# First norms by all-ones products, logarithm, exponential and a Newton step, with the conditioning layer done first

### Which function is being tuned?

```python
cq, wq = int8_like(c), ternary(w_proj)        # ternary: scaled by the mean of |w|, rounded to -1, 0, 1
scale, shift = split(cq @ wq + b_proj)
x = x * rsqrt(mean(x*x) + 1e-6) * rms_weight * (1 + scale) + shift

def ada_rmsnorm(x, time_emb, weight, w1, b1, w2, b2):
    h = silu(time_emb @ w1 + b1)
    scale, shift = split(h @ w2 + b2)
    return x * rsqrt(mean(x*x) + 1e-5) * weight * (1 + scale) + shift

nx = ada_rmsnorm(x, cond, w_norm1, t1_...)
q, k, v = rope(nx @ wq + bq), rope(nx @ wk + bk), nx @ wv + bv
x = x + softmax(q @ k.T / sqrt(32)) @ v @ wo + bo        # 16 heads
nx = ada_rmsnorm(x, cond, w_norm2, t2_...)
out = x + (gelu(nx @ w_gate) * (nx @ w_up)) @ w_down     # 512 tokens, 512 features, 2048 hidden
```

### What was edited?

The conditioning network's first-layer weights are loaded ahead of w_proj, and the layer is TensorE's first work; its exponential stands between ScalarE's second and third pass over w_proj. The embedding is multiplied quarter by quarter as the masks come. The sums of squares are made by products with a 128 x 128 tile of ones, so every partition holds them; ScalarE takes logarithm, exponential and a square on halves of the whole tile, and VectorE makes one Newton step, giving the negated inverse root (the scale factors of the embedding are negated to match). ScalarE's split of the second-layer weights moves behind the squares of the second norm, three of its four passes behind the second root.

```diff
             sp.dma_start(cond_all[:, :], w["cond"].to_broadcast([P, D])).then_inc(cond_in, 16)
+            sp.dma_start(mods_w[:, 0:KT, :], w["t1"][:, 0:KT, :]).then_inc(t1_in[0], 16)
             for k in range(KT):
                 sp.dma_start(wp[:, k, :], w["w_proj"][k]).then_inc(wp_in[k], 16)
-            sp.dma_start(mods_w[:, 0:KT, :], w["t1"][:, 0:KT, :]).then_inc(t1_in[0], 16)
...
-            inverse(0)
             pool.wait_ge(emb_done, 1)
             nc.gpsimd.memset(v[:, :, :, HD:2 * HD], 1.0).then_inc(memory_set, 1)
-            inverse(1)
...
-            def sum_squares(i, ps):
-
-                pe.wait_ge(folded, (KT - 1) * (i + 1))
-                for t in range(TT):
-                    mm = nc.tensor.matmul(ps[:, t:t + 1], x2T[:, 0, t * P:(t + 1) * P], ones[:, 0:1], start=True, stop=True)
-                mm.then_inc(ssq_done, 1)
+            def squares_on_all(i, ks):
+
+                for k in ks:
+                    pe.wait_ge(squared, i * KT + k + 1)
+                    mm = nc.tensor.matmul(bank[4 + i], ones[:, :], x2T[:, k, :], start=(k == 0), stop=(k == KT - 1))
+                if k == KT - 1:
+                    mm.then_inc(sums_set, 1)
+
+            def embedding(ps, ks):
+
+                for k in ks:
+                    pe.wait_ge(tern_done, 2 * k + 2)
+                    for m in range(2 * KT):
+                        for n, (weights, vector) in enumerate(((above, cint16), (below, ncint16))):
+                            mm = nc.tensor.matmul(ps[:, m:m + 1], weights[:, k, m * P:(m + 1) * P], vector[:, k:k + 1],
+                                                  start=(k + m + n == 0), stop=(k == KT - 1 and m == 2 * KT - 1 and n == 1))
+                if k == KT - 1:
+                    mm.then_inc(emb_done, 1)
 
             def broadcast(i, ps):
 
                 pe.wait_ge(ident_in, 32)
-                pe.wait_ge(inv_set, i + 1)
+                pe.wait_ge(inv_set, 1)
                 for t in range(TT):
                     mm = nc.tensor.matmul(ps[:, t * P:(t + 1) * P], inv[:, i, t:t + 1].to_broadcast([P, P]), ident32[:, :], start=True, stop=True)
                 mm.then_inc(bcast_done, 1)
 
+            pe.wait_ge(vecs_in, 16)
+            pe.wait_ge(t1_in[0], 16)
+            mlp_layer(0, 0, bank[0], range(KT)).then_inc(mlp1, 1)
             pe.wait_ge(ones_set, 1)
             for k in range(KT):
                 pe.wait_ge(abs_done, k + 1)
                 mm = nc.tensor.matmul(bank[5][:, 0:1], ones[:, :], absum[:, k:k + 1], start=(k == 0), stop=(k == KT - 1))
             mm.then_inc(abs_summed, 1)
-            pe.wait_ge(vecs_in, 16)
-            pe.wait_ge(t1_in[0], 16)
-            mlp_layer(0, 0, bank[0], range(KT - 1))
             pe.wait_ge(cond_step, 5)
-            pe.wait_ge(tern_done, 2 * KT)
-            layer(bank[2], 0, range(2 * KT), [(lambda k, m: above[:, k, m * P:(m + 1) * P], cint16),
-                                              (lambda k, m: below[:, k, m * P:(m + 1) * P], ncint16)]).then_inc(emb_done, 1)
-            sum_squares(0, bank[3])
-            mlp_layer(0, 0, bank[0], [KT - 1], KT - 1).then_inc(mlp1, 1)
-            broadcast(0, bank[4])
+            embedding(bank[2], [0])
+            squares_on_all(0, range(KT))
+            embedding(bank[2], range(1, KT))
             pe.wait_ge(t1_in[1], 16)
             pe.wait_ge(silu_done, 1)
-            mlp_layer(0, 1, bank[1], range(T1_WHOLE))
-            sum_squares(1, bank[3])
+            mlp_layer(0, 1, bank[1], range(T1_WHOLE - 1))
+            squares_on_all(1, range(KT))
+            mlp_layer(0, 1, bank[1], [T1_WHOLE - 1], T1_WHOLE - 1)
             pe.wait_ge(t1_lo, KT)
             pe.wait_ge(z_split, 2)
             layer(bank[1], T1_WHOLE, range(2 * KT - T1_WHOLE),
                   [(lambda k, m, p=p: t1_split[:, p, k, m * P:(m + 1) * P], z16[:, q, :]) for p, q in PARTS]).then_inc(mlp2, 1)
-            broadcast(1, bank[5])
...
+            nc.scalar.preload_act_table_set("natural_log_exp_and_others")
+
+            def exponential(i):
+                act.wait_ge(z_set, i + 1)
+                nc.scalar.activation(ez[:, i, :], z[:, i, :], ACT.Exp, scale=-1.0).then_inc(z_exp, 1)
+
             for k in range(KT):
+                if k == 2:
+                    exponential(0)
                 act.wait_ge(wp_in[k], 16)
                 nc.scalar.activation(above[:, k, :], wp[:, k, :], ACT.Abs, accum_out=absum[:, k:k + 1]).then_inc(abs_done, 1)
...
             squares(0, xT, lambda k: act.wait_ge(x_in, 16))
 
-            act.wait_ge(t1_in[1], 16)
-            for k in range(KT):
+            def roots(i):
+                act.wait_ge(sums_set, i + 1)
+                act.wait_ge(half_set, 3)
+                if i:
+                    act.wait_ge(inv_neg_set, 2)
+                for c in range(2):
+                    part = slice(c * S // 2, (c + 1) * S // 2)
+                    nc.scalar.activation(root[:, part], bank[4 + i][:, part], ACT.Ln, bias=eps_x[:, i:i + 1]).then_inc(log_set, 1)
+                for c in range(2):
+                    part = slice(c * S // 2, (c + 1) * S // 2)
+                    act.wait_ge(log_set, 2 * i + c + 1)
+                    nc.scalar.activation(root[:, part], root[:, part], ACT.Exp, scale=-0.5).then_inc(root_set, 1)
+                for c in range(2):
+                    part = slice(c * S // 2, (c + 1) * S // 2)
+                    act.wait_ge(root_set, 2 * i + c + 1)
+                    nc.scalar.activation(root_sq[:, part], root[:, part], ACT.Square, scale=0.5 ** 0.5).then_inc(root_squared, 1)
+
+            def t1_high(k):
                 nc.scalar.activation(t1_split[:, 0, k, :], t1_w2[:, k, :], ACT.Copy, scale=W_SCALE).then_inc(t1_hi, 1)
-                if k == 0:
-                    exponential(0)
+
+            roots(0)
             act.wait_ge(emb_step, 5)
             squares(1, xT, lambda k: act.wait_ge(scaled, k + 1), bias=emb[:, KT:2 * KT])
+            act.wait_ge(t1_in[1], 16)
+            t1_high(0)
+            roots(1)
+            for k in range(1, KT):
+                t1_high(k)
             high(1)
             high(0)
             act.wait_ge(mod_step, 3)
...
+            nc.scalar.preload_act_table_set("gelu_and_others")
...
+            dve.wait_ge(mlp1, 1)
+            nc.vector.tensor_tensor(z[:, 0, :], bank[0][:, 0:KT], vec("t1_b1"), ALU.add).then_inc(z_set, 1)
+            silu(0)
+            dve.wait_ge(silu_done, 1)
+            nc.vector.tensor_copy(z16[:, 0, :], z[:, 0, :]).then_inc(z_split, 1)
+            dve.wait_ge(z_split, 1)
+            nc.vector.tensor_tensor(z16[:, 1, :], z[:, 0, :], z16[:, 0, :], ALU.subtract).then_inc(z_split, 1)
             dve.wait_ge(abs_summed, 1)
...
-            for k in range(1, KT):
-                fold(0, k)
...
-            nc.vector.tensor_scalar(emb[:, 0:KT], emb[:, 0:KT], 1.0, SQRT_D, ALU.add, ALU.mult).then_inc(emb_step, 1)
+            nc.vector.tensor_scalar(emb[:, 0:KT], emb[:, 0:KT], 1.0, -SQRT_D, ALU.add, ALU.mult).then_inc(emb_step, 1)
             dve.wait_ge(emb_step, 6)
             nc.vector.tensor_tensor(emb[:, 0:KT], emb[:, 0:KT], vec("rms_weight"), ALU.mult).then_inc(emb_step, 1)
             dve.wait_ge(emb_step, 7)
-            token_sums(0, [(bank[3][:, 0:TT], TT)], 1e-6)
-
-            dve.wait_ge(mlp1, 1)
-            nc.vector.tensor_tensor(z[:, 0, :], bank[0][:, 0:KT], vec("t1_b1"), ALU.add).then_inc(z_set, 1)
-            t1_low(0)
-            silu(0)
-            dve.wait_ge(silu_done, 1)
-            nc.vector.tensor_copy(z16[:, 0, :], z[:, 0, :]).then_inc(z_split, 1)
-            dve.wait_ge(z_split, 1)
-            nc.vector.tensor_tensor(z16[:, 1, :], z[:, 0, :], z16[:, 0, :], ALU.subtract).then_inc(z_split, 1)
-            dve.wait_ge(bcast_done, 1)
+
+            def negative_inverse(i):
+
+                for c in range(2):
+                    part = slice(c * S // 2, (c + 1) * S // 2)
+                    dve.wait_ge(root_squared, 2 * i + c + 1)
+                    nc.vector.scalar_tensor_tensor(out=root_sq[:, part], in0=bank[4 + i][:, part], scalar=(1e-6, 1e-5)[i] * D, in1=root_sq[:, part],
+                                                   op0=ALU.add, op1=ALU.mult).then_inc(newton, 1)
+                for c in range(2):
+                    part = slice(c * S // 2, (c + 1) * S // 2)
+                    dve.wait_ge(newton, 2 * i + c + 1)
+                    nc.vector.scalar_tensor_tensor(out=inv_neg[:, part], in0=root_sq[:, part], scalar=1.5, in1=root[:, part],
+                                                   op0=ALU.subtract, op1=ALU.mult).then_inc(inv_neg_set, 1)
+
+            negative_inverse(0)
+            dve.wait_ge(inv_neg_set, 2)
             for k in range(KT):
-                nc.vector.scalar_tensor_tensor(out=xT[:, k, :], in0=xT[:, k, :], scalar=emb[:, k:k + 1], in1=bank[4],
+                nc.vector.scalar_tensor_tensor(out=xT[:, k, :], in0=xT[:, k, :], scalar=emb[:, k:k + 1], in1=inv_neg[:, :],
```

(57 more changed lines are left out.)

### Where does the old version spend its time?

One profiled execution on the slowest core, in us unless ns is written; L12 is line 12 of the kernel. 1 busy time (PEld: TensorE's weight loads), 2 busy tenths in 40 slices (PEclk: granted clock), 3 DMA queues, 4 the chain that ended last, 5 costly groups with the idle time before them and its releaser, 6 DMA issues.

```text
span 304.8 us, 3806 instructions; the slowest of 8 cores (302.6 to 304.9 us)
## 1 busy us (share of the span) xinstructions
PE 275.5 (90%) x1420; PEld 134.5 (44%) x1420; DVE 181.5 (60%) x284; ACT 142.5 (47%) x226; POOL 12.4 (4%) x26
## 2 busy tenths in 40 slices
PE   0379959999999998999998898999999999999995
PEld 0279933446445443222323453444444444444442
DVE  0195979897999578862427769973525343431113
ACT  1624756543416475768877715651515151421110
POOL 0002100000000002010100020000000000000000
PEclk9999999998799999999999899999999999999999
DMA  3999998199920050004904132196000000000003
GB/s 103 340 342 337 333 312 249 34 121 121 121 32 9 19 206 0 19 0 117 313 3 156 52 110 97 25 335 260 4 1 0 0 2 0 0 2 0 0 0 138
DMA packets 8272, 32.86 MB, mean 108 GB/s; under 512 B 1184, under 2 KB 4896, under 8 KB 6176
## 3 DMA queue, kind: packets, MB, share of 16 engines
q1 hardware_dynamic: 8256, 32.64, 38.0%
HBM read 27.92 MB, written 1.05 MB: 95 GB/s over the span
## 4 chain that ended last, share of the span: by engine, by line
PE 72%; DVE 11%; DMA 7%; ACT 5%; issue 2%; SPq 2%; POOL 0%; DVEq 0%; ACTq 0%; POOLq 0%
PE ring L417 19%; PE pair L652 13%; PE pair L417 12%; PE ring L539 9%; DVE mx L1071 4%; DMA mods_w<-in_t 4%; PE pair L425 3%; PE pair L509 3%; PE pair L507 3%; DMA attn_area<-qhl 2%; PE pair L549 2%; PE pair L609 2%; PE pair L458 2%; PE ring L609 2%; ACT osb L798 1%
## 5 line engine op out<-in xcount | busy, mean ns | idle before, releaser
L1071 DVE TENSOR_REDUCE mx<-pair 128x1 f32<-128x512 f32 x64 | 39.4, 682 | 7.5 <-PE pair L507 7.2
L652 PE MATMUL pair<-hT,attn_area 128*128 128x512 f16 x192 | 43.6, 379 | 0.0
L417 PE MATMUL pair<-nx,attn_area 128*128 128x512 f16 x168 | 38.1, 379 | 1.0 <-DVE nx L1017 0.5
L417 PE MATMUL ring<-nx,attn_area 128*128 128x512 f16 x168 | 37.4, 379 | 0.0
L791 ACT ACTIVATE probs<-pair 128x512 f32<-128x512 f32 x64 | 33.1, 603 | 2.8 <-PE pair L509 2.5
L539 PE MATMUL ring<-probs,v 128*64 128x512 f32 x128 | 31.0, 604 | 2.1 <-ACT osb L798 2.0
L652 PEld LDWEIGHTS pair<-hT,attn_area 128*128 128x128 f16 x192 | 18.8, 98 | 22.7
L417 PE MATMUL ring<-nx,wqkvo 128*128 128x512 f16 x96 | 24.0, 416 | 3.3 <-DVE nx L1015 3.1
L417 PEld LDWEIGHTS pair<-nx,attn_area 128*128 128x128 f16 x168 | 16.0, 98 | 22.0 <-DVE nx L1017 2.9
L872 ACT CAST hT<-qb 128x512 f16<-128x512 f32 x16 | 9.9, 618 | 33.4 <-DVE qb L1223 32.0
L417 PEld LDWEIGHTS ring<-nx,attn_area 128*128 128x128 f16 x168 | 16.4, 98 | 19.8
(11 more groups left out here) (141 smaller groups left out, 349.7 us busy)
## 6 DMA issues: line engine op xcount, KB each, us to landing
mods_w<-in_gud SPq DMA_DIRECT2D x4, 1536.0 KB, 9.2
mods_w<-in_t SPq DMA_DIRECT2D x1, 3072.0 KB, 15.1
attn_area<-qhl SPq DMA_DIRECT2D x24, 128.0 KB, 6.9
stage<-in_gud SPq DMA_DIRECT2D x2, 1536.0 KB, 7.7
probs<-in_gud SPq DMA_DIRECT2D x2, 1536.0 KB, 8.2
probs<-in_w_proj SPq DMA_DIRECT2D x4, 512.0 KB, 9.2
mods_w<-in_t SPq DMA_DIRECT2D x1, 2048.0 KB, 19.1
attn_area<-in_wqkvo SPq DMA_DIRECT2D x2, 1024.0 KB, 23.8
```

The source lines that it names most:

```text
L417: mm = nc.tensor.matmul(ps, lhs(p, k), rhs(q, k), start=(k == 0 and p + q == 0), stop=(k == KT - 1 and (p, q) == PARTS[-1]))
L652: mm = nc.tensor.matmul(bank[m], wdn[:, f // GF % 4, p, f % GF, m * P:(m + 1) * P], hT[:, q, f % 3, :], start=(f == 0 and p + q == 0), sto ...
L1071: nc.vector.tensor_reduce(mx[:, h, t:t + 1], bank[n], AX_X, ALU.max).then_inc(bank_free[n], 1)
```

### How fast was the old version?

| | |
|---|---|
| time, median of 3 runs | 330.07 us (329.96 to 349.23) |
| the profiled execution's own time | 307.04 us |
| its span (slowest core) | 304.8 us |
| TensorE busy | 275.5 us (90%) |
| VectorE busy | 181.5 us (60%) |
| ScalarE busy | 142.5 us (47%) |
| GpSimd busy | 12.4 us (4%) |
| chain that ended last | TensorE 72%, VectorE 11%, DMA 7%, ScalarE 5% |

### Did it help?

Change in run time: +2.6%.

The kernel became slower: 326.49 us median of 6 runs (314.95 to 337.61) against 329.88 for six runs of the kernel before (307.48 to 349.23). Both medians mix executions of two device states, so the comparison is the ratio of undisturbed runs, 1.0265 (95% interval 1.0225 to 1.0305): about 315.3 us against 307.5, or 8 us. The forecast was 332.4 against 330.07, which is 0.7% slower.

The account below looks back on a forecast made before the run. The chain through all engines before the first normal pass was taken as the bound: squares ending 33.4 plus 9.9 gives 43.3 us, 3 later, taken as 2.3; 332.4 us predicted, between 328.5 and 335.5, within 2% at 0.90.

Parts of the forecast that it names:

- The sum of w_proj ends near 21 us instead of 15, as the weights land behind and the exponential stalls two passes.: Kernel front: w_proj quarters land some 3 us later, two absolute-value passes wait for the exponential; sum near 21, not 15.
- The embedding is ready near 28.4.: Before the first norm: quarter-by-quarter multiplying takes back about 2 us; embedding vector ready near 28.4 us, not 24.46.
- The first norm's short chain replaces a long wait.: Embedding to first square: four half-width VectorE passes, 1.6 us, replace the wait 24.46 to 30.16; squares end near 33.4.
- 9.9 us from the last square to the first normal pass.: Behind the second norm's squares: ScalarE's splits, half-width passes and cast, then VectorE's low parts and modulation; 9.9 us against 7.5.
- The shift reaches the end.: Everything behind the first normal pass hangs on it, so its shift should reach the kernel's end nearly whole.
- The 0.7 us allowed for an earlier landing of the loads: Opening loads: the summed 3 us delay was taken as 2.3, allowing for an earlier landing.
- The way to the other side: Opening: one large load fills the slow queues, w_proj barely later, exponential stalls nothing, squares end at 29.5; about 329 us.

### Why was the prediction wrong?

The direction was right and the size was not: 0.7% slower was forecast, 2.65% was measured (about 8 us).

**The main cause.** It is the second norm's sum over the features, now four float32 products (eight instructions) of the 512-column squares with a 128 x 128 tile of ones, and ScalarE's work queued behind them. Of the 9.6 us by which the first `normal` pass starts later, 6.0 lie between the second norm's last square and that pass, 13.5 us instead of 7.5. With only the second norm in the old way that stretch was 8.3 us, and the ratio to the kernel before fell from 1.0265 to 1.0103: 1.6 points, 5 us, the largest part that any run took out. The products began at 34.53 us and took 6.65 us; ScalarE had finished its squares at 36.40 and its one split pass at 37.03, and waited 4.18 us for the sums. Only then came the roots, three more split passes and a cast, and VectorE's low parts behind the cast. With the roots merely moved behind the splits and the cast, which then fill that wait, the stretch was 8.6 us and the ratio 1.0169. So the order alone is 4.9 of those 6.0 us, and 3 us of the time.

**The rest.** Loading and doing the conditioning layer first costs 1.88% by itself, 5.8 us, with both norms in the old way. The new first norm, with the embedding multiplied quarter by quarter, gives some of that back: conditioning first and first norm new, second norm old, is the 1.0103 above, 0.85 points less. So the change is read in points as +1.9 for the conditioning layer first, -0.85 for the first norm, +1.6 for the second; by the intervals the last two are known to some 0.5 points, and in the traces of those two kernels the second norm's squares end only 1.5 us apart (38.44 and 36.95), which is 0.5 points. No run put the first norm alone back. The parts do not simply add: with the load order and the layer's place put back and both norms new, the ratio was 1.0287, as the first norm's products and the layer then hold up the embedding on TensorE by themselves.

Step by step:

- *The sum of w_proj ends near 21 us instead of 15, as the weights land behind and the exponential stalls two passes.* Right: the mean after it was taken at 21.32, and the layer ran from 11.17 to 18.1 (forecast: about 10 to 17). The stall is the small part: with the exponential behind all four passes the sum came 1.45 us earlier, counted from the layer's start.
- *The embedding is ready near 28.4.* Wrong: 31.41. The forecast priced the quarter-by-quarter embedding as a gain of 2 us and put no time on the first norm's products, which the change sets between the first quarter and the other three. In the chain they take 5.09 us from 23.84, and the last 48 embedding products follow only from 28.93, though the last mask was done at 27.10. Without them the vector would have been ready some 2.4 us earlier (an estimate: 0.57 us for the last quarter's products behind that mask, so that they end near 27.7 and not at 30.13). The other 0.6 is one small VectorE pass behind them, which took 0.81 us instead of 0.17 (30.41 to 31.22 us).
- *The first norm's short chain replaces a long wait.* Right: from the ready embedding to the second norm's first square it took 2.3 us (31.41 to 33.75) instead of 5.7; with both norms old and the conditioning layer first it took 6.3 (29.48 to 35.81). The squares still ended at 36.40, where 33.4 was forecast, because of the step above.
- *9.9 us from the last square to the first normal pass.* Wrong: 13.5. The queue was listed rightly, split by split, and its parts measured nearly as stated (roots 2.1 us, three splits 1.9, cast 1.8, low parts 2.5; the terms listed add up to 9.7, not 9.9). What was left out is the term ahead of it: the sum over features is itself work on TensorE, 6.65 us, of which 4.8 lie behind the last square (36.40 to 41.18).
- *The shift reaches the end.* Right: behind the first normal pass the span is 263.6 us, and was 264.6.

The two wrong steps fall short by 3.0 us ahead of the squares and by 3.6 behind them; 43.3 us forecast for the first normal pass and 49.93 measured differ by just that sum. Both are mainly one omission: the time of the all-ones products on TensorE was put at nothing, in the first norm (some 2.4 of the 3.0 us) and in the second. The 0.7 us allowed for an earlier landing of the loads did not come either. The way to the other side that was named, loads that fill the slow opening of the queues, did not happen: the conditioning weights were awaited until 11.17 us.

**Why a product costs that much.** In the kernel before, these sums were products of one column, eight instructions in 1.87 us for the second norm:

```profile
34.36 1.87 PE L450 MATMUL pair<-ones,x2T 128*128 128x1 f32 x8
```

The all-ones products have 512 columns in float32, and each of the four is two instructions. Where the granted clock read 0.50, the level of 1.2 GHz, they came 0.85 us apart; TensorE had stood idle from 31.9 to 34.5 us:

```profile
32.00:34.00 2.00, 0.00 (x0) 0.00 (x0) 1.97 (x5) 0.25 (x1) 0.00 (x0) 0.92 1.01 324
34.00:36.00 2.00, 1.47 (x2) 0.84 (x3) 1.72 (x4) 2.00 (x4) 0.00 (x0) 0.50 1.03 382
36.00:38.00 2.00, 2.00 (x3) 0.68 (x2) 0.83 (x1) 1.03 (x2) 0.00 (x0) 0.50 1.01 287
38.00:40.00 2.00, 2.00 (x4) 0.87 (x3) 0.00 (x0) 0.00 (x0) 0.00 (x0) 0.50 0.83 336
```

These are stages of the changed kernel's slowest core, with the granted clock behind the stage's length and five busy times (TensorE, weight loads, VectorE, ScalarE, GpSimd). With ten filling products (float16, on zeros, read by nobody) put into that idle time, the four cores whose clock stayed at 1.00 did the same eight instructions in 3.70 us and reached the first normal pass at 46 to 47 us, 10.6 us after the last square. So at the upper level 3.1 of the 6.0 us lost in that stretch remain. The four cores where the clock fell all the same reached the pass at 48 to 50 us, and the time, that of the slowest core, did not move (ratio 1.0278).

The Trainium skill, in "TensorE: Matmul & The Clock Gate", section "Wait — 56ns, not 53.3ns?", puts back-to-back products N/1.2 GHz apart at the lower level and N/2.4 GHz plus 2.5 ns at the upper, 426.7 and 215.7 ns for 512 columns. The trace agrees: the changed kernel's first float16 products of 512 columns, from 53 to 56 us at a granted clock of 0.50, come 0.43 us apart, and the ten filling products at 1.00 come 0.22 us apart. The float32 instructions here came at twice that, 0.85 and 0.43 us apart.

### What carries over to other kernels?

Replacing folds and one-column products by full-width all-ones products moves the reduction from engines that overlap to TensorE, so price it by its instructions at the pace of the clock that the stage really has (here 0.85 or 0.43 us for each float32 instruction of 512 columns, two to a product), and place it in the chain before counting what it saves. Where an engine must wait for such a product, look in that engine's queue for work that needs nothing from it: here three split passes and a cast were worth 3 us by order alone. And test the parts of a change together as well as alone, since one part can take the benefit of undoing another: putting the conditioning layer back in its place gave nothing while the new norms stood.

### What did the runs show of the hardware?

- The granted clock reads 1.00 over the first 30 us of every trace here (over the first 70 in the kernel before), but the pace does not always fit it: in the kernel before, the 512-column products came 0.43 us apart from 43.4 to 49.3 us, at a recorded 1.00, and 0.22 us apart from 49.6 us on. In the changed kernel the first norm's products came 0.85 us apart up to about 27 us and then 0.43, also at 1.00. So early in a trace the pace of like instructions is the better witness.
- The conditioning's second layer, in its part with whole float32 weights (12 one-column products, 24 instructions), was busy 2.9 us after the change and 5.2 before: its instructions came 0.11 us apart instead of 0.21. That is likely the clock's level again, though the granted clock read 1.00 in both; nothing in the chain waited for it.
- Cores of one run parted: the first normal pass started within 0.9 us on the eight cores before (39.45 to 40.33) and within 2.8 after (48.04 to 50.86). Two things differed from core to core after. The conditioning layer began between 10.11 and 12.13 us, when its weights had landed. The stretch from the last square to the pass, 7.49 us on every core before, took 12.1 to 13.6 us, and was shortest on the two cores whose clock had risen to 1.00 by 38 us.
- A VectorE pass of 128 x 4 elements took 0.81 us instead of 0.17 while GpSimd cleared a tile of 128 x 1024 (30.24 to 31.19 us), and 0.80 or 0.81 on all eight cores. In the kernel before with only the conditioning layer done first, where that clearing began 3.6 us behind the pass, it took 0.17 us. It stands in the chain, so some 0.6 us of the shift are likely this; no run took it away alone.
